# A fused eight-image conv kernel: sampler and adder-layer convolutions written as 64x64 quadrants

**Profile.** How to read it: one execution, slowest core, us unless ns; L and a number is a source line. 1 busy time by engine, 2 the same in 40 slices (tenths; PEclk the granted TensorE clock), 3 DMA queues, 4 the chain that set the end, 5 groups by cost and what they waited for, 6 DMA issues and landing times. The chain is left out here.

```text
span 3931.6 us, 58571 instructions
## 1 busy us (share of the span) xinstructions
PE 3267.5 (83%) x22186; PEld 1296.8 (33%) x22186; DVE 3075.4 (78%) x3332; ACT 2899.3 (74%) x2954; POOL 906.8 (23%) x974
## 2 busy tenths in 40 slices
PE   3777559999999999899999999997586786786666
PEld 2455333233333333333333334433132232232222
DVE  5888667999999999489999999983376666666555
ACT  1777325999999999399999999980365665656655
POOL 1100000000000000000000000000577777777775
PEclk8677669999999999999999999998797898888777
DMA  2200000000000000000000000000213123122211
GB/s 47 104 1 1 1 3 1 1 2 2 1 1 1 2 2 1 1 1 2 1 1 1 1 2 1 2 1 19 55 53 73 53 58 74 53 63 69 58 53 43
DMA packets 117620, 89.55 MB, mean 23 GB/s; under 512 B 96496, under 2 KB 98576, under 8 KB 117340
## 3 DMA queue, kind: packets, MB, share of 16 engines
q0 software_dynamic: 28672, 58.78, 5.3%
q1 hardware_dynamic: 87036, 26.30, 3.0%
q10 hardware_dynamic: 1632, 0.56, 0.1%
HBM read 65.60 MB, written 19.96 MB: 22 GB/s over the span
## 5 line engine op out<-in xcount | busy, mean ns | idle before, releaser
L1582 ACT ACTIVATE adder_layer_Z<-adder_layer_CP,AN 128x2048 f32 x984 | 1873.6, 2003 | 33.5 <-PE PS L1543 32.7
L1543 PE MATMUL PS<-adder_layer_Z,c_adder_out 128*32 128x512 f32 x16896 | 1844.5, 593 | 58.9 <-ACT adder_layer_Z L1582 32.2
L1628 DVE TENSOR_SCALAR adder_layer_Z<-adder_layer_CP,AW 128x2048 f32 x1128 | 1369.7, 1280 | 47.4 <-PE PS L1543 33.5
L1543 PEld LDWEIGHTS PS<-adder_layer_Z,c_adder_out 128*32 128x32 f32 x16896 | 648.7, 110 | 1254.3 <-issue 1173.6
L1999 POOL DMA_INDIRECT sampler_G<-neighbours,sampler_IDX x896 | 851.3, 950 | 372.7 <-issue 272.8
L2286 ACT ACTIVATE sampler_HY<-PS,G_hat 128x512 f32<-128x512 f32 x512 | 308.5, 685 | 274.7 <-PE PS L2165 212.3
L1635 DVE SCALAR_TENSOR_TENSOR adder_layer_Z<-adder_layer_CP,AW,adder_layer_Z 128x1024 f32<-128x1024 f32 x384 | 476.3, 1282 | 33.5 <-issue 33.5
L2058 DVE TENSOR_TENSOR sampler_G<-sampler_G,PS 128x1792 f32<-128x1792 f32 x64 | 129.3, 2021 | 157.2 <-DMA sampler_G<-neighbours,sampler_IDX 152.5
L2288 ACT ACTIVATE sampler_HY<-sampler_HY 128x2048 f32<-128x2048 f32 x128 | 244.5, 1910 | 9.0 <-issue 0.4
L1500 POOL MEMSET XP<- 128x4624 f32 x1 | 4.0, 3951 | 1046.8 <-PE PS L1559 1046.8
L1495 POOL MEMSET adder_layer_CP<- 128x4624 f32 x2 | 7.9, 3954 | 1020.2 <-POOLq L1490 1020.1
(11 more groups left out here) (380 smaller groups left out, 2816.3 us busy)
## 6 DMA issues: line engine op xcount, KB each, us to landing
sampler_G<-neighbours,sampler_IDX POOLq DMA_INDIRECT x896
neighbours<-top_k_zero SPq DMA_DIRECT2D x16, 578.0 KB, 7.3
neighbours<-sampler_HT SPq DMA_DIRECT2D x256, 32.0 KB, 1.7
X<-in_x SPq DMA_DIRECT2D x8, 256.0 KB, 6.4
out<-X SPq DMA_DIRECT2D x8, 256.0 KB, 3.1
P<-in_L_conv_conv_w SPq DMA_DIRECT2D x4, 144.0 KB
P<-in_L_conv_add_w SPq DMA_DIRECT2D x4, 144.0 KB
RAW<-in_L_conv_w SPq DMA_DIRECT2D x4, 144.0 KB
```

Source lines behind the costliest of these rows:

```text
L1543: mm = t.matmul(PS[32 * j:32 * j + 32, k, :], K["adder_out"][:, 32 * i:32 * i + 32], Z[:, r % SLOTS, j, c:c + BANK], start=False, stop=Fal ...
L1582: op = a.activation(z(r, j), seen(ch, ty, tx), ACT.Relu, bias=ANf[:, weight(ty, tx, j, i)])
L1628: op = v.tensor_scalar(z(r, j), seen(ch, ty, taps[0]), AWf[:, weight(ty, taps[0], j, i)], 0.0, ALU.subtract, ALU.max)
```

**Old kernel.**

- time, median of 3: 3935.15 us (3934.74 to 3935.42)
- the profiled execution's own time: 3933.44 us
- its span: 3931.6 us
- PE busy: 3267.5 us, 83%
- DVE busy: 3075.4 us, 78%
- ACT busy: 2899.3 us, 74%
- POOL busy: 906.8 us, 23%
- mean granted TensorE clock: 0.892

**Reference program.**

```python
# L1, twice: conv3x3, adder3x3, batch norm over the batch; ReLU, the second time with a residual
def _adder3x3(x, w):          # out[co] = -sum |patch - w[co]|
    ...
# L2: two quantised convs with batch norm, 4 bits, and a residual
def quantize_act(x, a_bit):
    n = 2.0 ** a_bit - 1.0
    return ste_round(jnp.clip(x, 0.0, 1.0) * n) / n
# L3: residual block of two convs, then a modulated deformable conv whose offsets are a conv too
def modulated_deform_conv(x, off_w, off_b, dc_w, dc_b):
    off_out = conv2d(x, off_w) + off_b[None, :, None, None]
    o = off_out[:, :2 * DG * K].reshape(Bb, DG, K, 2, Hh, Ww)
    mask = jax.nn.sigmoid(off_out[:, 2 * DG * K:]).reshape(Bb, DG, K, Hh, Ww)
    ...
    g = deform_sample(x, py, px) * mask[:, :, None]      # bilinear gather of 4 corners
    out = jnp.einsum('odck,bdckhw->bohw', wr, g)
    return out + dc_b[None, :, None, None]
```

**Modification.** Layer 1's adder convolution is written as layer 0's, in quadrants, with its weights and its input in natural channel order; so layer 0's end turns its output to natural order (seven banks of it before the statistics are there, then scale, bias and bank 0), and ScalarE applies them from PSUM. In the sampler each convolution computes both half images at once, the lower one (k = 1) with the two batch images swapped in the partitions. A source that is itself swapped in its lower half leaves out the rows where a tap crosses the middle; `edges` adds those twelve one-row products afterwards. Vector work of stages 1 and 3 takes a whole image, and channel numbers and the transposed offsets are unswapped where they are read.

```diff
                         if q % 2 == 0:
-                            block_weights(v, WC[i], ps9, "half_perm" if q else "half_nat")
+                            block_weights(v, WC[i], ps9, "half_nat")
...
                 CBANK = CHUNK * PX // BANK
-                BANKS = [0, 2, 1, 3, 4, 6, 5, 7] if layer == 0 else list(range(NBANK))
+                BANKS = [0, 2, 1, 3, 4, 6, 5, 7]
...
                             t.sem_inc(z_free[slot], 1)
-                        if layer == 0:
-                            for n in range(0, NBANK, 2):
+                        for n in range(0, NBANK, 2):
+                            if quantiser:
                                 quantiser.pe_before(t, n)
                                 quantiser.pe_before(t, n + 1)
-                                for tap in range(TAPS):
-                                    for i in range(2):
-                                        k = BANKS[n + i]
-                                        for h in range(HALVES):
-                                            r, o = 64 * h, 64 * (h ^ i)
-                                            mm = t.matmul(PS[o:o + 64, k, :], WC[0][r:r + 64, tap, r:r + 64],
-                                                          patch(src, k, tap)[r:r + 64], start=(tap == 0),
-                                                          stop=(tap == TAPS - 1), skip_group_check=True)
-                                mm.then_inc(c_ps, 2)
-                        else:
-                            for k in range(NBANK):
-                                for tap in range(TAPS):
-                                    mm = t.matmul(bank(k), WC[1][:, tap, :], patch(src, k, tap), start=(tap == 0),
-                                                  stop=(tap == TAPS - 1))
-                                mm.then_inc(c_ps, 1)
+                            for tap in range(TAPS):
+                                for i in range(2):
+                                    k = BANKS[n + i]
+                                    for h in range(HALVES):
+                                        r, o = 64 * h, 64 * (h ^ i)
+                                        mm = t.matmul(PS[o:o + 64, k, :], WC[layer][r:r + 64, tap, r:r + 64],
+                                                      patch(src, k, tap)[r:r + 64], start=(tap == 0),
+                                                      stop=(tap == TAPS - 1), skip_group_check=True)
+                            mm.then_inc(c_ps, 2)
                         t.wait_ge(ready, 1)
                         if quantiser:
                             t.wait_ge(c_sb, NBANK)
...
+                        def to_natural(k):
+
+                            for h in range(HALVES):
+                                o = 64 * (h ^ (k // 2 % 2))
+                                mm = t.matmul(PS[o:o + 64, k, :], K["to_nat"][:, 64 * h:64 * h + 64],
+                                              SO[:, BANK * k:BANK * k + BANK], start=True, stop=True,
+                                              skip_group_check=True)
+                            mm.then_inc(nat_ps, 1)
+
+                        if not layer:
+                            for k in range(1, NBANK):
+                                t.wait_ge(s_sb, k + 1)
+                                to_natural(k)
                         gn.pe(t, 1, K["mean_pair"][:, :])
+                        t.wait_ge(normed, 1)
                         if layer:
-                            t.wait_ge(normed, 1)
                             for k in range(NBANK):
-                                for h in range(HALVES):
-                                    o = 64 * (h ^ (k // 2 % 2))
-                                    mm = t.matmul(PS[o:o + 64, k, :], K["to_nat"][:, 64 * h:64 * h + 64],
-                                                  SO[:, BANK * k:BANK * k + BANK], start=True, stop=True,
-                                                  skip_group_check=True)
-                                mm.then_inc(nat_ps, 1)
+                                to_natural(k)
+                        else:
+                            t.matmul(PS[:, 0, 128:129], K["to_nat"][:, :], gn.scale[:, 0:1], start=True, stop=True)
+                            t.matmul(PS[:, 0, 129:130], K["to_nat"][:, :], gn.bias[:, 0:1], start=True,
+                                     stop=True).then_inc(nat_ps, 1)
+                            t.wait_ge(border, 1)
+                            to_natural(0)
 
...
                         gn.act(a, 1)
                         if not layer:
-                            a.wait_ge(normed, 1)
-                            for b in range(NB):
+                            a.wait_ge(nat_ps, NBANK)
+                            a.activation(natural[:, :], PS[:, 0, 128:130], ACT.Copy)
+                            a.drain().then_inc(border, 1)
+                            for b in (1, 2, 3, 0):
+                                if b == 0:
+                                    a.wait_ge(nat_ps, NBANK + 1)
                                 a.activation(P2[:, b, 1:H + 1, 1:W + 1],
-                                             SO[:, PX * b:PX * b + PX].rearrange("p (y x) -> p y x", y=H), ACT.Relu,
-                                             scale=gn.scale[:, 0:1], bias=gn.bias[:, 0:1])
+                                             PS[:, 2 * b:2 * b + 2, :].rearrange("p a (y x) -> p (a y) x", x=W),
+                                             ACT.Relu, scale=natural[:, 0:1], bias=natural[:, 1:2])
                             a.drain()
...
+            STAGES = [0, None, 1, None, 2, None, 3, None, 4, 5, None, 6]
+            ROWS = H // 2
             RING, LAG = 4, 2
...
 
-            def convolve(t, w, src, k, last=True):
-                for tap in range(TAPS):
-                    y, x = 16 * k + tap // 3, tap % 3
-                    mm = t.matmul(pre(k), w[:, tap, :], src[:, y:y + 16, x:x + W], start=(tap == 0),
-                                  stop=(last and tap == TAPS - 1))
+            def convolve(t, w, src, turned, last=True):
+
+                def product(r, o, k, tap, first, rows):
+                    y, x = ROWS * k + tap // 3 + first, tap % 3
+                    return t.matmul(pre(k)[64 * o:64 * o + 64, W * first:W * (first + rows)],
+                                    w[64 * r:64 * r + 64, tap, 64 * r:64 * r + 64],
+                                    src[64 * r:64 * r + 64, y:y + rows, x:x + W], start=(tap == 3),
+                                    stop=(last and tap == 5), skip_group_check=True)
+
+                for tap in (3, 0, 1, 2, 6, 7, 8, 4, 5):
+                    for k in range(2):
+                        across = turned and tap // 3 == 2 - 2 * k
+                        for r in range(2):
+                            mm = product(r, r ^ k, k, tap, 1 if across and k else 0, ROWS - 1 if across else ROWS)
+                return mm
+
+            def edges(t, w, src):
+
+                for tap in (0, 1, 2, 6, 7, 8):
+                    k = 0 if tap > 5 else 1
+                    for h in range(2):
+                        r, row = (h, 0) if k else (h ^ 1, ROWS - 1)
+                        y, x = ROWS * k + tap // 3 + row, tap % 3
+                        mm = t.matmul(pre(k)[64 * h:64 * h + 64, W * row:W * row + W],
+                                      w[64 * r:64 * r + 64, tap, 64 * r:64 * r + 64],
+                                      src[64 * r:64 * r + 64, y:y + 1, x:x + W], start=False, stop=True,
...
             def stage_pe(t, b, i):
-                s, k = STAGES[i]
+                s = STAGES[i]
                 if s == 0:
                     if b:
                         t.wait_ge(off_t, b)
-                    convolve(t, W1, XP[:, b], k).then_inc(quant_ps, 1)
+                    convolve(t, W1, XP[:, b], False).then_inc(quant_ps, 1)
                 elif s == 1:
                     t.wait_ge(acts, 2 * b + 2)
-                    convolve(t, W2, AP, k).then_inc(layer2_ps, 1)
+                    convolve(t, W2, AP, True).then_inc(layer2_ps, 1)
+                    t.wait_ge(layer2_ps, 2 * b + 1)
+                    edges(t, W2, AP).then_inc(layer2_ps, 1)
                 elif s == 2:
                     if b == 0:
                         t.wait_ge(w_sb, 1)
-                    t.wait_ge(layer2, 2 * b + 2)
-                    convolve(t, WB[0], XP[:, b], k).then_inc(block1_ps, 1)
+                    t.wait_ge(layer2, b + 1)
+                    convolve(t, WB[0], XP[:, b], False).then_inc(block1_ps, 1)
                 elif s == 3:
                     t.wait_ge(block1, 2 * b + 2)
-                    convolve(t, WB[1], T1, k).then_inc(block2_ps, 1)
+                    convolve(t, WB[1], T1, True).then_inc(block2_ps, 1)
+                    t.wait_ge(block2_ps, 2 * b + 1)
+                    edges(t, WB[1], T1).then_inc(block2_ps, 1)
                 elif s == 4:
-                    t.wait_ge(block2, 2 * b + 2)
```

(111 more changed lines are left out.)

1 line of the change is left out of this document (removed).

**Forecast.** The touched part was taken as bound by TensorE where nothing else runs: layer 1's adder convolution and the first image's convolutions before the gathers. -25.5 + 4.5 - 18.5 = -39.5 us gave 3895.6 us, range 3886 to 3910 us.

**Outcome.** The edit saved 1.0% of the run time.

The changed kernel takes 3894.83 us (median of 4 runs, 3894.08 to 3895.74) against 3934.97 us for the kernel before; the ratio is 0.9898, with a 95% interval of 0.9882 to 0.9914. A second set of runs gave 3893.53 us beside 3933.86 us, ratio 0.9899 (0.9882 to 0.9915).

A forecast was written before the change was run, and what follows sets the result against it.

The forecast's parts named there:

- layer 0's end: Seven banks turned ahead of the statistics delay them 2.5 us, turning scale and bias adds about 2 us; cost 4.5 us.
- the box sum behind the convolution: Layer 1: image 2's box sum comes due only when the convolution has ended; four VectorE operations give back 5 us.
- the sampler's gain: Ahead of the gathers: three first-image convolutions halve, 24 us together, about 5.5 us given back; net 18.5 us.
- The gather loop: GpSimd's 896 gathers, 851.3 us busy plus 272.8 us of issue, fill the loop; it waits only before the first.
- Layer 1's convolution: Layer 1's adder convolution in quadrants falls from 64.21 us to 31.4 plus some 2 us; about 30.5 us go.
- Edge products, the whole image's vector work and the rest: Sampler's start: edge products after two convolutions and unsplit whole-image vector work give back about 5.5 us.
- the quadrants did not overlap: Opposite case: no overlap as in layer 0, so turns, edges and unsplit vector work add about 10 us, 3945 us; slower 0.02.
- The convolutions of images 1 to 3: Inside the gather loop, these sampler convolutions are off GpSimd's path and save nothing.
- the time follows the first gather one for one: Sampler's start: the net 18.5 us moves the table stores and the first gather forward alike.

The follow-up runs named there:

- three early banks: The changed kernel, but layer 0 turns banks 1 to 3 to natural order at the start of chunk 1, not at the end; alone 3888.53 us.

**Why the prediction was right.**

The kernel became 40.1 us faster (3934.97 to 3894.83 us); 39.5 us had been forecast, and 3895.6 us. The cause is that TensorE's 64x64 products in different quadrants of the array run at once, in the two places where the kernel waits for a convolution: layer 1's, and those of the sampler's first image. With the same 288 products of layer 1 issued one quadrant after the other, the convolution took 106.5 us in place of 33.6 us, and the kernel 3965.17 us. (In that order neighbours also add to the same result in PSUM, which no run tells apart from the quadrant.) The two places add up: the adder layers' part of the change alone took 24.3 us off, the sampler's alone 15.6 us.

That forecast and measured time lie 0.6 us apart is in part luck. By the profiles the stages that the change touches give 40.8 us (30.6 - 6.5 - 2.8 + 19.5), where 39.5 us were forecast. Of these terms the box sum behind the convolution was priced 1.5 us too low, layer 0's end 1.7 us too high and the sampler's gain 1.0 us too low. The gather loop, which the forecast left alone, takes 1 to 2 us back.

Point by point:

- Layer 1's convolution was to lose about 30.5 us, by the rate of layer 0, which had quadrants already. It fell from 64.2 to 33.6 us.
- A box sum left over behind the shorter convolution was to give 5 us back. VectorE's four operations do stand there, 1656.80 to 1662.07 us, and TensorE waits 6.61 us behind the convolution, 1.39 us before. The profiled pair shows the stretch of the maps 4.1 us longer (963.4 to 967.5), but the profile before is 2.3 us too long in its second half, by chance: with the sampler alone changed, and layer 1 as before, the stretch was 961.0 us. So the price is about 6.5 us. With this box sum moved to the middle of the maps the stretch was 961.6 us.
- Layer 0's end was to cost 4.5 us; it cost 2.8 us (16.5 to 19.3). The seven banks hold the statistics' matmul up: VectorE waits 2.93 us for it, 0.71 us before, which is 2.2 us and near the 2.5 us assumed. The second half was sized too large: turning scale and bias adds 0.9 us, not 2. The bias is ready at 1616.16 us, and the ReLU starts at 1617.20 us, 1.04 us later; before, it started 0.1 us after it.
- The sampler's start was to gain 18.5 us net; it gained 19.5 us (102.1 to 82.6). The three float32 convolutions of the first image ahead of the stores fell from 17.4, 18.4 and 15.7 us to 9.5, 10.3 and 7.8 us, 23.9 us together, where 24 had been assumed. The bfloat16 one between them did not halve, 4.1 to 3.7 us: it runs at a granted clock of 0.55 now, behind a wait of 1.9 us, and ran at 1.00 before. Edge products, the whole image's vector work and the rest give back 4.4 us, not 5.5; the edge products of a float32 convolution take only 0.69 us.
- If the quadrants did not overlap, the prediction put the time at 3945 us, with the convolutions costing what they did. That was too low: the same products one quadrant after the other cost 42.3 us more than the 128x128 form in layer 1 alone (106.5 against 64.2 us).
- The convolutions of images 1 to 3 were to be worth nothing, since GpSimd's issue of 896 gathers fills the loop. With three of nine taps there, TensorE was busy 56 us less in the loop and the kernel took 3894.6 us, the same. The loop is not quite untouched by the change, though; see below.
- That the time follows the first gather one for one, the step that turns the sampler's 19.5 us into time, was assumed from the chain of waits. With 20 of the 64 table stores issued by another queue, the first gather came 9.4 us earlier in its stretch (73.2 us in place of 82.6) and the kernel took 3883.86 us, 11 us less, of which 9.4 us are this step's and the rest spread between profiles.

The forecast left out two terms, which the profiled pair shows as +3.1 and +2.3 us. The first is in stages that the change does not touch. It is clock: two groups of eight matmuls of the attention took 3.70 and 1.99 us before, at a granted clock of 1.00, and 5.40 and 3.75 us after, at 0.68 and 0.52. First before, then after:

```profile
46.01 3.70 PE L407 MATMUL PS<-attention_sq,c_sum 128*128 128x512 f32 x8 [2.80 <-DVEq L482]
75.90 1.99 PE L428 MATMUL PS<-qk,attention_COV 128*128 128x256 f32 x8 [0.81 <-DVEq L509]
```

```profile
45.95 5.40 PE L407 MATMUL PS<-attention_sq,c_sum 128*128 128x512 f32 x8 [2.81 <-DVEq L482]
77.69 3.75 PE L428 MATMUL PS<-qk,attention_COV 128*128 128x256 f32 x8 [0.81 <-DVEq L509]
```

Over the profiles of all kernels run, the start of layer 0's convolution lies between 592.2 and 596.0 us. The kernel before has one of the earliest, and kernels with the whole change have both ends of the range, 592.2 and 596.0 us, so this is spread and not the change. It is probably one reason why the profiles differ by 37.8 us where the medians differ by 40.1 us. The second is partly the change: of 896 gathers, counted in the timelines, 23 last over 1.0 us before and 21 with the adder part alone, but 26 to 29 with the new sampler, which has VectorE operations on whole images. The time that these lie above 0.95 us sums to 5.7 and 5.3 us there, and to 6.6 to 7.9 us with the new sampler, so an estimated 1 to 2 us are the change's, and the rest of the 2.3 us is spread. The loop's length alone would not show it: 1123.2 and 1124.7 us with the old sampler, 1124.2 to 1126.5 us with the new one.

**What to carry to other kernels.**

Half of a block-diagonal 128x128 weight is zeros; written as 64x64 products in four quadrants the float32 convolution took half the time, if neighbours in the queue lie in different quadrants (33.6 us against 64.2 us, but 106.5 us in the wrong order). Price such a gain only where TensorE is what ends the wait, and look behind it for work that the long convolution hid: here 6 of 30 us went to a box sum, and came back when it was moved. When an engine that never waits issues a fixed list, as GpSimd does its 896 gathers, what stands ahead of its first instruction is worth its full time, and TensorE's work beside it nothing (56 us less changed no time), so the idle queue of another engine is worth using there: with that, the box sum and three early banks, 3875.67 us. VectorE's work beside it is not free: 24 more operations of 0.69 us made the loop 4.4 us longer. And compare stretches over several profiles before a few us are put down to a change: one profile of the kernel before hid 2.3 us of a cost of some 6.5 us.

**What the runs showed of the hardware.**

Gathers issued by GpSimd get longer while VectorE runs single-input float32 operations: under nine 0.69 us writes of 128x1024 back to back each gather took 1.24 us, otherwise mostly 0.94 us, and the loop grew by 4.4 us for 24 such writes. It is not VectorE's work of every kind: beside a 2.29 us operation of 128x2048 with one input in PSUM, right behind these writes, the gathers took 0.94 us. The Trainium skill, page "SBUF — State Buffer", § Who interferes with whom, says that VectorE's two-port modes and GpSimd lock each other out of a shared port pair for a whole instruction. The trace agrees that they meet; that a gather is held by a port, and for how long, no run here shows, since each is longer by only 0.3 us.

A 64x64x512 float32 product in a quadrant costs 0.37 us when the next one is in the same quadrant (106.52 / 288), and 0.12 us when four quadrants alternate (33.60 / 288): 3.2 times. Both convolutions start at a granted clock of 0.50; layer 0's, at the full clock, has 0.11 us a product (15.68 / 144).

TensorE's clock differed between profiles at the same instruction. In the kernel before, matmuls of layer 1's convolution took 592 ns, and up to 1190 ns at its start, behind 6.9 us of idle time: the two levels of 2.4 and 1.2 GHz, with a granted clock of 0.70 in its first 7.3 us and 1.00 after them. In the attention, in code common to both kernels, two groups of eight matmuls took 3.70 and 1.99 us in one profile and 5.40 and 3.75 us in the other, 3.5 us in all, with a granted clock of 1.00 in the one and of 0.68 and 0.52 in the other.
